# Two attention and feed-forward layers on one core: load order, score bias as a pass of its own, a factored second FFN product, and wider combine-weight copies

### What does this kernel compute?

```python
def _L0_xattn_ref(query, key, value, mask, Wq, bq, Wk, bk, Wv, bv, Wo, bo, rpe_table):
    ...
    energy = jnp.einsum('bhqd,bhkd->bhqk', Q, K) / scale
    energy = energy + bias.transpose(2, 0, 1)[None]          # rpe_table[bucket]
    energy = jnp.where(mask, neg, energy)
    attn = jax.nn.softmax(energy, axis=-1)
    ...
def _L0_ffn_ref(x, U1, V1, b1, U2, V2, b2):                  # D 128, FF 512, RANK 32
    P = jnp.einsum('bsd,dr->bsr', x, U1)
    H = jax.nn.gelu(jnp.einsum('bsr,rf->bsf', P, V1) + b1)
    Q = jnp.einsum('bsf,fr->bsr', H, U2)
    return jnp.einsum('bsr,rd->bsd', Q, V2) + b2
def _L1_ffn_ref(x, gate_w, w_gate, w_up, w_down, sw_gate, sw_up, sw_down):
    logits = _l2norm(xf) @ _l2norm(gate_w).T
    ...                                                      # sigmoid, top 8 of 16, normalised: combine
    g = jnp.einsum('nd,edh->neh', xf, w_gate)
    u = jnp.einsum('nd,edh->neh', xf, w_up)
    y = jnp.einsum('neh,ehd->ned', jax.nn.silu(g) * u, w_down)
    routed = jnp.einsum('ned,ne->nd', y, combine)
    shared = jax.nn.silu(xf @ sw_gate) * (xf @ sw_up) @ sw_down
    return (routed + shared).reshape(b, l, d)
x = x + _L0_xattn_ref(_layernorm(x), ctx, ctx, mask, ...)
x = x + _L0_ffn_ref(_layernorm(x), ...)
x = x + _L1_xattn_ref(_layernorm(x), ctx, ctx, ...)
x = x + _L1_ffn_ref(_layernorm(x), ...)
```

### Which lines change?

Five things are changed together. (1) The loads are put in another order: `small` is first and 96 KB instead of 176 KB; the contexts of pairs 1 to 3 come early; the x of pair 0, and the weights `second`, are issued by ScalarE; the masks are issued later by GpSimd, each with a semaphore of its own; the windows are loaded after more of the stacks. (2) The layer-0 bias matmuls become a step `score_bias` with a place of its own in TensorE's order, and the window copies are made in halves. (3) The product U2·V2 is no longer computed at the start; for each pair `ffn_rank` writes U2 products of the four chunks of H to four 32-row groups of one PSUM tile, ScalarE copies it out, and `ffn_down` multiplies it by V2 repeated four times. (4) The experts are reordered in `gate` so that the spread copy of the combine weights reads 8 KB runs instead of 1 KB runs. (5) The orders of all engines and the slot lists are drawn anew.

```diff
-CLEARED = ("K00", "Q00", "K10", "Q10", "K01", "Q01", "K11", "Q11")
+CLEARED = {"dve": ("K00", "Q00", "K10", "K01", "Q01"), "pool": ("Q10", "K11", "Q11")}
+COPIES = {"S": ("dve", "dve", "act", "act"), "T": ("dve", "dve", "act", "pool")}
...
-        w2 = sb("w2", [128, FCH, D])
+        fq = sb("fq", [128, TOK])
...
+        def halves(rows, c):
+            return rows.rearrange("p (a h) k -> p a h k", a=2)[:, :, 4 * c:4 * c + 4]
...
                 for k in range(2):
-                    src = bass.AP(tensor=comb_d.tensor, offset=(p % 2) * EXPERTS * TOK + k * TOK,
-                                  ap=[[0, 64], [2 * TOK, ECH], [1, TOK]])
-                    sp.dma_start(cbS[64 * k:64 * k + 64, p % 2], src).then_inc(sem(f"spread{p % 2}_in"), 16)
+                    src = bass.AP(tensor=comb_d.tensor, offset=((p % 2) * 2 + k) * ECH * TOK, ap=[[0, 64], [1, ECH * TOK]])
+                    sp.dma_start(cbS[64 * k:64 * k + 64, p % 2].rearrange("s c t -> s (c t)"), src).then_inc(sem(f"spread{p % 2}_in"), 16)
...
+            load(small, small_d, "small")
             load(rel_in, rel_in_d, "rel")
+            load_ctx(1, 4)
+            load_ctx(0, 1)
             load(rowb[:], rows_d.partition_broadcast(128), "rows")
             load_x(1, 4)
+            load(wdown[:], wdown_d, "wdown")
+            load(wgu[:], wgu_d, "wgu")
+            fixed_rows(1, 0)
+            fixed_rows(0, 1)
             fixed_rows(0, 0)
-            load_ctx(0, 1)
-            load_x(0, 1)
-            load(second[:], second_d, "second")
-            fixed_rows(0, 1)
-            load(wgu[:], wgu_d, "wgu")
             store_windows()
-            fixed_rows(1, 0)
-            load_ctx(1, 4)
-            load(wdown[:], wdown_d, "wdown")
-            load(small, small_d, "small")
             stack("K", 0, 0, 0)
+            stack("K", 0, 0, 1)
+            stack("K", 1, 0, 0)
+            stack("Q", 1, 0, 0)
+            stack("K", 2, 0, 0)
+            fixed_rows(1, 1)
+            stack("Q", 2, 0, 0)
             load_windows()
-            stack("K", 2, 0, 0)
-            stack("K", 2, 1, 0)
-            stack("K", 0, 0, 1)
             stack("K", 1, 0, 1)
             stack("Q", 0, 0, 0)
-            stack("K", 1, 0, 0)
-            stack("Q", 1, 0, 0)
-            stack("Q", 2, 0, 0)
...
-            load_masks()
...
+            residual(0, 3)
+            load_mask("S")
+            load_mask("T")
...
-            def add_bias(dst, t, c):
+            def score_bias(t, p, b, c):
+                if p == 0 and b == 0:
+                    if c == 0:
+                        pe.wait_ge(sem(f"mask_{t}_in"), 16)
+                    copies_ready(pe, t, c)
+                dst = fill(pe, f"{t}0{p}{b}{c}")
...
-            def ffn_down(p, k):
-                freed(pe, f"f{p}{k}")
-                ...
-                for f in (2 * k, 2 * k + 1):
-                    for b in range(2):
-                        ins = pe.matmul(dst[:, b * D:(b + 1) * D], fh[:, f, b * SEQ:(b + 1) * SEQ], w2[:, f],
-                                        start=(f == 0 and b == 0), stop=(f == FCH - 1), skip_group_check=True)
+            def ffn_rank(p):
+                freed(pe, f"f{p}0")
+                freed(pe, f"f{p}1")
+                dst = fill(pe, f"fq{p}")
+                for f in range(FCH):
+                    ins = pe.matmul(dst[RANK * f:RANK * f + RANK, 0:TOK], u2[:, f], fh[:, f], start=True, stop=True)
+                filled(ins, f"fq{p}")
+            def ffn_down(p):
+                freed(pe, f"fq{p}")
+                dst = fill(pe, f"fy{p}")
+                for b in range(2):
+                    ins = pe.matmul(dst[:, b * D:(b + 1) * D], fq[:, b * SEQ:(b + 1) * SEQ], v2, start=True, stop=True)
+                filled(ins, f"fy{p}")
...
+            first_ffn()
             bias_rows()
             less_bias(0)
             less_bias(1)
             turn_ctx(0)
+            turn_ctx(1)
+            turn_ctx(2)
+            turn_x(0, 0)
             project("K", 0, 0)
...
-            second_ffn()
...
+            score_bias("S", 0, 0, 0)
+            scores(0, 0, 0, 0)
+            score_bias("S", 0, 0, 1)
+            project("K", 0, 3)
             scores(0, 0, 0, 1)
+            score_bias("S", 0, 1, 0)
```

More of the change, by code:

```diff
@@ L133, in bass_xattn_ffn_moe @@
         relp = early[0:HEADS, 1792:2176].bitcast(BF16).rearrange("p (n j) -> p n j", n=3)
-        rel_in, small = early[0:BUCKETS, 2176:2448], early[0:RANK, 2448:3856]
+        rel_in, small = early[0:BUCKETS, 2176:2448], early[0:RANK, 2448:3216]
         onehot, table = rel_in[:, 0:REL + 1], rel_in[:, REL + 1:REL + 1 + HEADS]
-        v1, u2t, u1t, v2 = (small[:, n:n + m] for n, m in ((0, FF), (FF, FF), (2 * FF, D), (2 * FF + D, D)))
-        gate = small[0:EXPERTS, 2 * FF + 2 * D:2 * FF + 3 * D]
+        v1, u1t = small[:, 0:FF], small[:, FF:FF + D]
+        gate = small[0:EXPERTS, FF + D:FF + 2 * D]
         first = sb("first", [128, 276])
@@ L194, in cleared, with copies_ready @@
         def cleared(eng, name):
-            n = CLEARED.index(name)
-            eng.wait_ge(sem("cleared_early" if n < 4 else "cleared_late"), n % 4 + 1)
+            on = "dve" if name in CLEARED["dve"] else "pool"
+            eng.wait_ge(sem(f"cleared_{on}"), CLEARED[on].index(name) + 1)
+        def copies_ready(eng, t, c):
+            for on in ("dve", "act", "pool"):
+                if on in COPIES[t]:
+                    eng.wait_ge(sem(f"bias_{t}_{on}"), COPIES[t].count(on) * (c + 1))
+        def halves(rows, c):
+            return rows.rearrange("p (a h) k -> p a h k", a=2)[:, :, 4 * c:4 * c + 4]
         def parts(t, l, p):
@@ L319, in _ @@
-            stack("K", 1, 0, 2)
+            stack("Q", 1, 0, 2)
+            stack("K", 0, 0, 2)
             clear_max_rows(0, 0)
             stack("Q", 2, 0, 2)
-            stack("Q", 1, 0, 2)
+            stack("K", 1, 0, 2)
+            stack("K", 2, 0, 2)
             stack("Q", 0, 0, 2)
-            stack("K", 0, 0, 2)
+            stack("Q", 2, 0, 3)
+            stack("K", 0, 0, 3)
+            stack("K", 1, 0, 3)
+            stack("Q", 1, 0, 3)
+            clear_max_rows(0, 1)
             stack("K", 2, 0, 3)
-            clear_max_rows(0, 1)
@@ L344, in _ @@
             max_rows(1, 1, 0)
+            stack("K", 0, 1, 2)
             clear_max_rows(1, 0)
+            stack("K", 2, 1, 2)
+            max_rows(1, 1, 1)
             stack("K", 1, 1, 2)
[L347 to L351, removed]
             stack("K", 1, 1, 3)
             clear_max_rows(1, 1)
+            stack("K", 2, 1, 3)
+            stack("K", 0, 1, 3)
             store_weights(0)
@@ L358, in _ @@
             stack("Q", 2, 1, 2)
+            stack("Q", 0, 1, 3)
+            stack("Q", 1, 1, 3)
+            stack("Q", 2, 1, 3)
             store_weights(1)
-            stack("Q", 0, 1, 3)
-            stack("Q", 2, 1, 3)
             max_rows(1, 2, 0)
-            stack("Q", 1, 1, 3)
+            store(0)
             spread_weights(1)
-            store(0)
             max_rows(1, 2, 1)
@@ L386, in clear_stack, with load_mask @@
             def clear_stack(name):
[L387 to L392, removed]
+                pool.memset(stacks[name][:], 0.0).then_inc(sem("cleared_pool"), 1)
+            def load_mask(t):
+                pool.dma_start(bias[t][96:128], masks_d["ST".index(t)].rearrange("r (g h k) -> r g h k", g=4, h=HEADS))\
+                    .then_inc(sem(f"mask_{t}_in"), 16)
             def clear_values(w, b):
@@ L557, in _, with load, load_x @@
         def _(act):
+            def load(to, src, name):
+                act.dma_start(to, src).then_inc(sem(f"{name}_in"), 16)
+            def load_x(first, last):
+                load(xr[:, first:last].rearrange("s p b d -> s (p b) d"),
+                     x_d[2 * first:2 * last].rearrange("b s d -> s b d"), f"x{first}")
             def copy_out(dst, use, cols=TOK):
@@ L686, in turned_gate @@
                 free(act.activation(gateT[:], src[:, 0:EXPERTS], ACT.Copy), "gt")
-            act.dma_start(first[:], first_d).then_inc(sem("first_in"), 16)
-            act.dma_start(wqk[:], wqk_d).then_inc(sem("wqk_in"), 16)
+            load(first[:], first_d, "first")
+            load_x(0, 1)
+            load(wqk[:], wqk_d, "wqk")
+            load(second[:], second_d, "second")
+            gate_squares()
+            first_ffn()
             bias_part(0)
@@ L973, in _ @@
             clear_stack("K10")
-            clear_stack("Q10")
+            clear_stack("K01")
             variance(0, 0)
+            gate_clamp()
+            clear_stack("Q01")
+            normalize(0, 0)
+            gate_scale()
+            value_bias()
             variance(0, 1)
@@ L1217, in turned @@
                 w = p % 2
-                if l == 0 and p == 0 and b == 0 and c == 0:
-                    windows_ready("T")
-                dst = fill(pe, f"T{l}{p}{b}{c}")
-                if l == 0:
-                    add_bias(dst, "T", c)
```

(131 more changed lines are left out.)

547 lines of the change are left out of this document (266 added, 281 removed), and 36 rows, old and new, of the table SLOTS.

### What did one profiled run look like?

The page is one execution under the profiler, slowest core; times in us unless marked ns, Lnnn a source line. Parts: engine busy times, 40 slices in busy tenths (PEclk is TensorE's granted clock), DMA queues, the critical chain, the costliest instruction groups (busy, mean ns, idle before and its releaser), DMA issues.

```text
span 205.6 us, 4883 instructions
## 1 busy us (share of the span) xinstructions
PE 170.9 (83%) x1875; PEld 115.3 (56%) x1875; DVE 126.9 (62%) x300; ACT 106.4 (52%) x189; POOL 77.9 (38%) x153
## 2 busy tenths in 40 slices
PE   2380994999997899964899999899863999999994
PEld 0150562434454566332565869579642667987983
DVE  7230989975256873699268864898856277654220
ACT  3150259564866338731777765746462787234200
POOL 8650699323010241333013201784204623035372
PEclk9998569999999999997699999999996699999999
DMA  5999913333033320222021304411167000073910
GB/s 133 357 329 199 186 52 102 87 102 81 9 81 80 102 80 13 67 64 51 10 67 36 89 3 120 88 42 38 41 137 155 3 8 0 6 168 66 203 30 26
DMA packets 26663, 18.04 MB, mean 88 GB/s; under 512 B 6048, under 2 KB 25904, under 8 KB 26448
## 3 DMA queue, kind: packets, MB, share of 16 engines
q1 hardware_dynamic: 26256, 16.28, 31.9%
q0 software_dynamic: 96, 1.05, 2.5%
q10 hardware_dynamic: 288, 0.40, 0.6%
HBM read 9.76 MB, written 0.61 MB: 50 GB/s over the span
## 4 chain that ended last, share of the span: by engine, by line
PE 47%; DMA 17%; SPq 13%; issue 6%; POOL 6%; DVE 6%; ACT 5%; POOLq 1%; DVEq 0%; ACTq 0%
SPq L248 10%; PE two_s L1298 7%; PE two_s L1192 7%; PE one_m L1237 6%; PE two_s L1184 6%; DMA cbS<-in_small 6%; POOL hid_h L473 4%; DMA cbS<-combine_scratch 3%; DMA stack_Q<-nmT 3%; PE one_m L1327 3%; ACT pt_p L619 3%; PE one_m L1269 2%; PE one_m L1258 2%; DVE mx L907 2%; PE one_m L1155 2%
## 5 line engine op out<-in xcount | busy, mean ns | idle before, releaser
L907 DVE TENSOR_REDUCE mx<-two_s 128x8 f32<-128x1024 f32 x32 | 37.9, 1219 | 7.2 <-PE two_s L1192 7.1
L619 ACT ACTIVATE pt_p<-two_s 128x1024 f32<-128x1024 f32 x32 | 31.9, 1024 | 10.2 <-PE two_s L1192 8.9
L1298 PE MATMUL two_s<-xnT,wgu 128*128 128x256 f32 x128 | 30.3, 384 | 0.0
L1298 PEld LDWEIGHTS two_s<-xnT,wgu 128*128 128x128 f32 x128 | 23.4, 190 | 3.5 <-issue 0.6
L473 POOL TENSOR_TENSOR hid_h<-hid_h,cbS 128x512 f32<-128x512 f32 x16 | 19.9, 1268 | 11.3 <-DMA cbS<-combine_scratch 11.3
L441 POOL TENSOR_TENSOR rb<-xr,rowb 128x256 f32<-128x256 f32 x12 | 8.6, 723 | 36.9 <-DVE xr L931 36.9
L1237 PE MATMUL one_m<-pt_p,va 128*32 128x128 f32 x512 | 21.3, 292 | 1.2 <-ACT pt_p L619 1.2
L900 DVE TENSOR_SCALAR xn<-xr,mv,rstd 128x128 f32<-128x128 f32 x32 | 19.7, 790 | 2.7 <-POOL rstd L419 2.5
L419 POOL TENSOR_TENSOR rstd<-ve,half 128x2 f32<-128x2 f32 x16 | 12.3, 768 | 22.1 <-DVE ve L895 22.0
L913 DVE STREAM_TRANSPOSE ct<-one_m 128x256 f32<-128x256 f32 x16 | 7.2, 449 | 19.1 <-PE one_m L1237 18.9
L657 ACT ACTIVATE hid_h<-two_s 128x512 f32<-128x512 f32 x16 | 9.6, 597 | 17.6 <-PE two_s L1298 17.6
(11 more groups left out here) (118 smaller groups left out, 292.8 us busy)
## 6 DMA issues: line engine op xcount, KB each, us to landing
cbS<-combine_scratch SPq DMA_DIRECT2D x8, 512.0 KB, 5.9
stack_K<-ksp SPq DMA_DIRECT2D x48, 64.0 KB, 2.0
stack_Q<-qsp SPq DMA_DIRECT2D x48, 64.0 KB, 2.0
wgu<-in_wgu SPq DMA_DIRECT2D x1, 1088.0 KB, 7.9
cbS<-rel_bias_scratch SPq DMA_DIRECT2D x3, 224.0 KB, 10.6
wdown<-in_wdown SPq DMA_DIRECT2D x1, 576.0 KB, 9.1
bias_s<-in_masks POOLq DMA_DIRECT2D x1, 512.0 KB, 9.6
bias_t<-in_masks POOLq DMA_DIRECT2D x1, 512.0 KB, 11.0
```

The costliest lines, as they stand in the source:

```text
L619: free(act.activation(at(f"p{l}{p}{b}{c}")[:].rearrange("p a j q -> p a (j q)"), src[:], ACT.Exp), use)
L907: free(dve.tensor_reduce(mx[:, l, p % 2, b, c].rearrange("p a j -> p (a j)"), src[:].rearrange("p a (j k) -> p (a j) k", j=4), AX.X, ALU.m ...
L1298: ins = pe.matmul(dst[:, k, n * TOK:(n + 1) * TOK], w[:, f:f + 128], xnT[:, p], start=True, stop=True)
```

### How fast was the old version?

| what | value |
| --- | --- |
| median of 3 runs | 209.75 us (208.92 to 211.15) |
| profiled execution: its own time, its span | 207.38 us, 205.6 us |
| PE busy | 170.9 us (83%) |
| DVE busy | 126.9 us (62%) |
| ACT busy | 106.4 us (52%) |
| POOL busy | 77.9 us (38%) |
| mean granted TensorE clock | 0.942 of full speed |

### Faster or slower?

Change in run time: -5.4%.

| what | before | after |
| --- | --- | --- |
| median, first measurement (4 runs each) | 210.45 us (208.92 to 213.77) | 200.45 us (197.54 to 202.24) |
| median, repeated (17 and 6 runs) | 210.21 us | 202.03 us |
| median, repeated again (18 and 6 runs) | 209.86 us | 202.49 us |
| profiled execution: its own time, its span | 207.38 us, 205.6 us | 201.23 us, 199.4 us |
| PE, DVE busy | 170.9, 126.9 us | 166.2, 122.2 us |

The ratio is 0.946 (95% interval 0.929 to 0.963) in the first measurement, and 0.974 (0.962 to 0.986) and 0.974 (0.967 to 0.981) in the repeats. The ratios are formed from the executions close to each kernel's fastest, so they are not the quotients of the medians. By the medians the change is worth 10.0, 8.2 and 7.4 us; the ratio of 0.974 stands for some 5.5 us. The forecast was 202.8 us, 7 us less than the 209.75 us it started from.

The account below looks back on a forecast made before the run. The prediction took the opening to be bound by loads. It subtracted 5 us for the opening, 1 for the bias pass and 1 for the 8 KB runs from 209.75 us, giving 202.8 us, range 196 to 210 us.

Parts of the forecast that it names:

- 8 KB runs: At the kernel's end: longer runs may shorten the 6.6 us copy of combine weights that feeds GpSimd; 1 us counted.
- factored FFN: Second FFN product: a ScalarE copy and a round trip per pair, perhaps a little TensorE time saved; zero counted.
- opening: Kernel start, bound by loads: waits, U2·V2 and half clock give up to 14 us, of which only 5 us is counted.
- bias pass: Layer-0 bias matmuls set apart: no work moves away, but waits for VectorE are filled; about 1 us.
- 5.1 us wait: At 15 to 20 us: TensorE stands for the load of small behind the large weights; forecast to go with small first.
- first score products: After the opening: read as ending only at about 44 us.
- nearly always busy: TensorE from about 44 to 140 us: hardly idle, so time won ahead of it should carry through.
- half-clock stretch: TensorE at 20 to 30 us, 1.2 GHz: its 9.7 us should shrink by up to 4.8 us if TensorE does not stand.
- way to the other side: Masks and windows after the stacks start first scores later than 44 us; with mid-kernel stalls about 213 us; slower by over 1%: 0.12.

### Why was the prediction right, and which of its terms were not?

The number was right: 202.8 us was forecast, and the changed kernel measured 200.45, 202.03 and 202.49 us, against 209.9 to 210.5 us before. That is in part luck, since the terms behind it were not the ones that paid. The main causes are the factored FFN and the bias matmuls as a pass of their own. With the factored FFN alone, the kernel before took 207.20 us instead of 211.18, 4.0 us less. With each bias pass put back directly ahead of its score products, the changed kernel took 205.18 us instead of 202.03, 3.1 us more. The two need not add up, and the second is measured in an order drawn for separate passes, but together they cover most of the 7.4 to 10.0 us between the medians; the opening gave 1 to 3 us, and the 8 KB runs nothing that shows. The terms of the forecast were 5, 1, 0 and 1 us for opening, bias pass, FFN and 8 KB runs; their errors cancelled. The new orders of the engines and slots, apart from all this, were not tested by themselves.

- **The opening was forecast to be bound by the load of small and to give 5 us: mis-sized, because of what stood right behind it.** In the kernel before TensorE does work without a pause from the landing of small (20.3 us) to the query part that ScalarE takes at 29.45 us. But with this load issued first and nothing else changed, the kernel got slower, 213.17 us against 211.18. The 5.1 us wait vanished, and TensorE stood 6.0 us for ScalarE's query parts instead, since ScalarE stood 4.8 us for the relative-bias windows, which landed at 27.5 us. The copies of these windows then held VectorE and GpSimd against each other, and VectorE came to the first row maximum at 42.1 us instead of 38.0. In the changed kernel it comes at 35.2 to 36.1 us: ScalarE makes the query parts before the window copies, and the normalizations and GpSimd's clears are done before the windows land.
- **The first score products were read as ending at 44 us: that was pair 1.** The first ones end at 37.05 us. Nor is TensorE nearly always busy from there to 140 us: it is busy 87.5 of the 96 us from 44 on, and the bias pass found its room there.
- **The half-clock stretch was forecast to shrink once TensorE did not stand: it moved.** Before, TensorE ran at 0.51 of full clock from 20 to 30 us, after its idle time. In the changed kernel it stands 6.1 us up to 33.7 us, and the mean clock from 30 to 43 us is 0.61. Eight bias matmuls take 1.05 us there, and 0.61 us at full clock.
- **The way to the other side (windows and masks later than the stacks, so that the scores start late) was half right.** The windows were issued from 20.9 instead of 13.4 us and landed at 31.5 instead of 25.8 us, and the new 6.1 us wait is for them. The scores still started earlier, because TensorE had done all its work ahead of them by 27.6 us.
- **The bias pass was forecast to fill waits for VectorE, 1 us: mis-sized, and other waits.** It measured 3.1 us. From 60 to 120 us TensorE is busy 52.24 us with the separate pass and 49.45 us with the joined one. The waits for VectorE's row maximum are equal, 3.1 us from 40 to 120 us; the joined version has five more of 0.4 to 0.6 us each, for small steps of ScalarE, VectorE and GpSimd.
- **The factored FFN was counted as zero: wrong.** The round trip was charged against a small saving. The old product's 64 matmuls took 8.8 us; now 32 of 390 ns each, four row groups side by side, take 2.6 us, and 16 more take 2.7 us. The ScalarE copies cost 1.5 us in all, on an engine that is busy for about half of the span.
- **The 8 KB runs were counted as 1 us: nothing shows.** With 1 KB runs the changed kernel took 202.74 us against 202.03, inside the spread, and a 512 KB copy landed after 5.8 us against 5.9.

The changed kernel's own 6.1 us wait could not be won by the load orders tried. With the windows early and the expert weights late the first row maximum started 4 us earlier, but the first exponential came at 48.2 us (46.8 to 48.3 in the changed kernel), and the kernel took 205.75 us. SyncE's issue of stack copies, some 0.6 us each and in order, and the landing of the first max rows behind the weights (6.2 us instead of 1.9) took it back. Whether a TensorE and ScalarE order drawn for early windows would keep those 4 us was not tried, nor a kernel with its masks loaded at another time.

### What carries over to other kernels?

The longest wait in the opening of a kernel can lie on the chain and still be worth nothing, when the next load or copy stands right behind it: one load moved alone, and timed, shows it. Work that depends on nothing recent (here a bias pass into a free PSUM tile) can be worth a place of its own in an in-order engine's program. A product with a small inner rank was cheap on TensorE here, since its parts went into different row groups of one PSUM tile, even with a copy and a second matmul behind it. And a large load issued just ahead of small copies on the critical path delayed them by 2 to 4 us each.

### What did the runs show of the hardware that was not expected?

One VectorE instruction can be held for as long as GpSimd works without a pause. In the kernel before, eight normalizations of 128x128 f32 took from 0.34 to 6.05 us each; the one of 6.05 us ran from 30 to 36 us while GpSimd ran a 96x2048 copy, two 128x2048 clears and the first of the clears of the values. With the clears moved away the slowest took 1.89 us. With the normalization moved away instead, a bias_t copy in its place took 6.53 us, where the two had taken 0.72 and 1.36 us. The Trainium skill, "SBUF — State Buffer", Who interferes with whom, has VectorE and GpSimd share a port pair that one instruction holds until it ends; the trace agrees that they hold each other up, but the wait here spans several GpSimd instructions, the longest of which is 1.9 us. In the kernel before it cost about 1 us, since TensorE had the first score tile full only at 37.05 us and VectorE was free at 38.0. With small loaded first it cost 4.5 us (37.6 and 42.1 us), and GpSimd was held too: a power of 128x2 elements took 4.15 us beside VectorE's copies, where the first one in the kernel before took 0.72 us.
